# Adding the key side values to the scores: from a TensorE product with ones to an addition on GpSimd

### What is the reference?

```python
scores = einsum('bthd,bshd->bhts', q, k * scale)      # q from layernorm(x), k and v from the context
scores = scores + attn_bias[:, None, None, :]          # one value for each key
scores = scores + pad[:, None, None, :]                # 0 for a valid key, -inf for a padded one
attn = softmax(scores, axis=-1)
x = x + tanh(g_xattn[0]) * (einsum('bhts,bshd->bthd', attn, v).reshape(b, sq, 512) @ out_w.T + out_b)
x = x + tanh(g_ffn[0]) * experts(layernorm(x))         # top-1 of 8, capacity 640, relu, 512 -> 2048 -> 512
```

### What does the change do?

The product of ones with the side values is taken out of the scores, for all 128 pieces. One product at set-up ("side") spreads the 154 side values over the 128 partitions, and VectorE copies them to bias_wide. In each body GpSimd adds them to the copied scores, in SBUF, block by block (add_bias), ahead of its subtraction of the maximum, and VectorE's maximum of a block now waits for that addition. Some of the orders around it change too: GpSimd's divide(1) moves ahead of scale_x, VectorE's sums(1) ahead of q_lower(1), ScalarE's gate_exponentials ahead of normalise_x, and at set-up the side values are made after the low parts of the first queries, with fewer steps.

```diff
@@ -153,7 +153,7 @@
 
 EARLY = ([("wT", 1, c) for c in range(DC)] + [("cx", b, 0) for b in range(BATCH)] + [("bias", 0, 0)]
          + [("wT", 0, c) for c in range(DC)] + [("k", m, 0) for m in range(DC)])
-LATE = ([("wT", 2, c) for c in range(DC)] + [("v", b, 0) for b in range(BATCH)] + [("gw", 0, 0)]
+LATE = ([("side", 0, 0)] + [("wT", 2, c) for c in range(DC)] + [("v", b, 0) for b in range(BATCH)] + [("gw", 0, 0)]
         + [("wT", 3, c) for c in range(DC)] + [("vb", b, r) for b in range(BATCH) for r in range(3)])
 SETUP = EARLY + LATE
 AT_SETUP = {use: n for n, use in enumerate(SETUP)}
@@ -224,7 +224,7 @@
         h2 = A("h2", [P, GT, D])
         h2T = A("h2T", [P, DC, GTOK])
         tgbo = A("tgbo", [P, D])
-        bias_parts = A("bias_parts", [P, BATCH, QK], F32R)
+        bias_wide = A("bias_wide", [P, BATCH, KEYS])
         keys = A("keys", [2, 2, BATCH])
         qmask = A("qmask", [P, QH])
         biasT = A("biasT", [P, 3 * DC])
@@ -346,6 +346,8 @@
         q_hi = sem("q_hi")
         q_ready = sem("q_ready")
         scores_ready = sem("scores_ready")
+        bias_spread = sem("bias_spread")
+        biased = sem("biased")
         max_ready = sem("max_ready")
         s_shifted = sem("s_shifted")
         exp_ready = sem("exp_ready")
@@ -683,6 +685,17 @@
             def stages(I, batch, batch1):
                 g, p = num(I), par(I)
 
+                def add_bias(t):
+
+                    if not has(I, 0):
+                        return
+                    if is_fixed(I) and g == 0 and t == 0:
+                        pool.wait_ge(bias_spread, 1)
+                    st = s[p][:, t, :].rearrange("p (h k) -> p h k", h=HEADS)
+                    pool.wait_ge(scores_ready, g * 4 + 2 * t + 2)
+                    pool.tensor_tensor(st, st, bias_wide[:, batch, :].unsqueeze(1).to_broadcast([P, HEADS, KEYS]),
+                                       ALU.add).then_inc(biased, 1)
+
                 def shift(t):
 
                     if not has(I, 0):
@@ -770,24 +783,28 @@
                             bounds_check=NE * CAP - 1, oob_is_err=False).then_inc(
                                 y_scattered if very_last else row_scattered[p2], 16)
 
-                return shift, divide, scale_x, base, count, mix, scale_row, dispatch
+                return shift, divide, scale_x, base, count, mix, scale_row, dispatch, add_bias
 
             def body(I, batch, batch1):
-                shift, divide, scale_x, base, count, mix, scale_row, dispatch = stages(I, batch, batch1)
+                shift, divide, scale_x, base, count, mix, scale_row, dispatch, add_bias = stages(I, batch, batch1)
+                add_bias(0)
+                add_bias(1)
                 shift(0)
                 shift(1)
                 divide(0)
+                divide(1)
                 scale_x()
                 base(0)
                 base(1)
                 count()
-                divide(1)
                 mix()
                 scale_row()
                 dispatch()
 
             def tail(last, after, end):
-                shift, divide, _, base, count, mix, scale_row, dispatch = last
+                shift, divide, _, base, count, mix, scale_row, dispatch, add_bias = last
+                add_bias(0)
+                add_bias(1)
                 shift(0)
                 shift(1)
                 divide(0)
@@ -798,14 +815,14 @@
                 dispatch()
                 base(1)
                 scale_row()
-                _, _, _, base, count, mix, scale_row, dispatch = after
+                _, _, _, base, count, mix, scale_row, dispatch, _ = after
                 base(0)
                 base(1)
                 scale_row()
                 count()
                 mix()
                 dispatch()
-                _, _, _, _, count, mix, _, dispatch = end
+                _, _, _, _, count, mix, _, dispatch, _ = end
                 count()
                 mix()
                 dispatch()
@@ -822,7 +839,9 @@
                 keys_lower(m)
             before, start = head_bodies(stages)
             before[2]()
-            shift, divide, scale_x, *_ = start
+            shift, divide, scale_x, *_, add_bias = start
+            add_bias(0)
+            add_bias(1)
             shift(0)
             shift(1)
             divide(0)
@@ -1022,8 +1041,8 @@
                 exponentials(1)
                 q_upper(1)
                 ctx_upper(1)
+                gate_exponentials()
                 normalise_x()
-                gate_exponentials()
 
             def tail(last, after, end):
                 pt_upper, scores_out, exponentials, _, h2T_copy, ctx_upper, _, normalise2, _, gate_exponentials = last
@@ -1234,7 +1253,6 @@
             for hh in range(QH):
                 small(dve.memset(qmask[hh * HD:(hh + 1) * HD, hh:hh + 1], 1.0))
             small(dve.memset(bias[:, :, :], PADDED))
-            small(dve.memset(bias_parts[:, :, :].bitcast(F32), 0.0))
 
             def row_stats(g, st, mv, ve, stats, var, scaled):
@@ -1264,15 +1282,6 @@
                 for b in range(BATCH):
                     small(dve.tensor_scalar(bias[:, b, :], bias[:, b, :], keys[:, 0, b:b + 1], None, ALU.add))
 
-                dve.wait_ge(consts_made, 2)
-                low = h2[0:2, 0, 0:BATCH * KEYS].rearrange("p (b k) -> p b k", b=BATCH)
-                both = bias_parts[0:2, :, 0:KEYS]
-                small(dve.tensor_copy(both, bias[0:2, :, :]))
-                small(dve.tensor_tensor(low, bias[0:2, :, :], both.bitcast(F32), ALU.subtract))
-                small(dve.tensor_scalar(both, both.bitcast(F32), ident[0:2, 0:1], None, ALU.mult))
-                small(dve.scalar_tensor_tensor(both, low, ident[0:2, 1:2], both.bitcast(F32), ALU.mult, ALU.add))
-                for hh in range(1, QH):
-                    small(dve.tensor_copy(bias_parts[0:2, :, hh * KEYS:(hh + 1) * KEYS], both.bitcast(F32)))
                 dve.sem_inc(sides_made, 1)
 
             def plan_consts():
@@ -1349,7 +1358,7 @@
                 def row_max(t):
                     if not has(I, 0):
                         return
-                    dve.wait_ge(scores_ready, g * 4 + 2 * t + 2)
+                    dve.wait_ge(biased, g * 2 + t + 1)
                     dve.tensor_reduce(mx[p][:, t, :], s[p][:, t, :].rearrange("p (h k) -> p h k", h=HEADS), AX,
                                       ALU.max).then_inc(max_ready, 1)
@@ -1492,10 +1501,10 @@
                 q_lower(0)
                 if has(I, 2):
                     stats_of_x(num(I, 2), (I[0] + 1, I[1]))
+                sums(1)
                 q_lower(1)
                 ctx_lower(1)
                 gate()
-                sums(1)
                 residual(0)
                 residual(1)
                 cumulative()
@@ -1558,10 +1567,16 @@
                     if m:
                         keys_low(m - 1)
                 keys_low(DC - 1)
-                sides()
                 q_lower(0)
                 q_lower(1)
+                sides()
                 stats_of_x(1, (0, 1))
+                n = AT_SETUP[("side", 0, 0)]
+                dve.wait_ge(setup_full, n + 1)
+                dve.tensor_copy(bias_wide[:, :, :], sbank(n)[:, 0:BATCH * KEYS].rearrange(
+                    "p (b k) -> p b k", b=BATCH)).then_inc(bank_free[n % SETUP_BANKS], 1)
+                dve.wait_ge(bank_free[n % SETUP_BANKS], n // SETUP_BANKS + 1)
+                dve.sem_inc(bias_spread, 1)
                 _, row_max, _, _, sums, xnT_lower, q_lower, *_ = start
                 row_max(0)
                 row_max(1)
@@ -1708,6 +1723,10 @@
                     pe.wait_ge(key_sides_loaded, 16 * N_KEY_SIDES)
                     pe.transpose(bank[:, 3 * DC:3 * DC + P], b1_rows, ident[:, :])
                     last = pe.transpose(bank[:, 0:3 * DC], bias_rows, ident[0:3 * DC, 0:3 * DC])
+                elif what == "side":
+                    pe.wait_ge(sides_made, 1)
+                    last = pe.matmul(bank[:, 0:BATCH * KEYS], ones[0:1, :], few[0:1, 200:200 + BATCH * KEYS],
+                                     start=True, stop=True)
                 elif what == "gw":
                     pe.wait_ge(sides_loaded, 16 * N_SIDES)
                     for m in range(DC):
@@ -1797,7 +1816,6 @@
                         if is_fixed(I) and g == 0:
                             pe.wait_ge(kb_done, DC)
                             pe.wait_ge(kb_hi, QH * DC)
-                            pe.wait_ge(sides_made, 1)
                             pe.wait_ge(consts_made, POOL_CONSTS)
                     if is_fixed(I) and g == 1 and t == 0:
                         for n in range(len(SETUP) - SETUP_BANKS, len(SETUP)):
@@ -1810,10 +1828,8 @@
                         pe.wait_ge(scores_ready, g * 4 + (2 * t + q - 1))
                     for mm in range(2):
                         m = 2 * q + mm
-                        pe.matmul(sc[q][:, mm, 0:QK], ones_r[:, :], bias_parts[:, batch, :],
```

(4 more changed lines are left out.)

### Where does the old version spend its time?

How to read it: one execution, slowest core, us unless ns; L and a number is a source line. 1 busy time by engine, 2 the same in 40 slices (tenths; PEclk the granted TensorE clock), 3 DMA queues, 4 the chain that set the end, 5 groups by cost and what they waited for, 6 DMA issues and landing times.

```text
span 1155.9 us, 20379 instructions
## 1 busy us (share of the span) xinstructions
PE 1088.1 (94%) x6864; PEld 990.0 (86%) x6864; DVE 685.4 (59%) x1196; ACT 523.9 (45%) x810; POOL 319.9 (28%) x401
## 2 busy tenths in 40 slices
PE   6889999999999999849999999999999999999996
PEld 5689999999999998637888889988989999998885
DVE  4477777777777777634346653356633453335773
ACT  5465555666666655432334543226423322333541
POOL 4335666666666666420001000010000010001000
PEclk9989999999999999959999999999999999999998
DMA  9841222222222211232326552227452224224640
GB/s 335 292 146 56 74 74 74 91 74 73 81 79 76 81 60 46 98 111 101 128 75 211 175 160 71 91 100 246 145 166 74 75 89 155 74 74 176 218 139 17
DMA packets 66316, 135.18 MB, mean 117 GB/s; under 512 B 4011, under 2 KB 4153, under 8 KB 66165
## 3 DMA queue, kind: packets, MB, share of 16 engines
q1 hardware_dynamic: 61269, 120.31, 30.6%
q0 software_dynamic: 4720, 12.83, 2.9%
q10 hardware_dynamic: 176, 0.07, 0.0%
HBM read 101.42 MB, written 34.49 MB: 118 GB/s over the span
## 4 chain that ended last, share of the span: by engine, by line
PE 86%; issue 3%; DVE 3%; ACT 2%; POOL 1%; DMA 1%; ACTq 0%; DVEq 0%; POOLq 0%; SPq 0%
PE sc L1766 12%; PE sc L1768 12%; PE sc L1767 12%; PE acc L1766 12%; PE acc L1768 11%; PE acc L1767 11%; PE tp L1788 4%; PE sc L1813 2%; PE tp L1828 1%; PE tp L1768 1%; PE tp L1767 1%; PE tp L1766 1%; PE tp L1866 1%; PE tp L2040 1%; ACT ctxTh L968 1%
## 5 line engine op out<-in xcount | busy, mean ns | idle before, releaser
L1140 ACT ACTIVATE hid<-sc,b1T 128x320 f32<-128x320 f32 (+2 forms) x169 | 88.2, 524 | 316.6 <-PE sc L1768 240.2
L845 POOL DMA_INDIRECT out_dram<-xr x27 | 27.0, 1000 | 613.2 <-DVE xr L1669 607.6
L1610 DVE CAST hidT1h<-hid 128x256 fp32r<-128x256 f32 (+2 forms) x64 | 24.6, 385 | 141.7 <-ACT hid L1140 136.2
L692 POOL TENSOR_TENSOR s<-s,mx 128x1232 f32<-128x1232 f32 x32 | 72.4, 2263 | 46.9 <-DVE mx L1353 46.8
L701 POOL TENSOR_TENSOR s<-s,rden 128x1232 f32<-128x1232 f32 x32 | 72.1, 2254 | 32.3 <-DVE rden L1402 32.3
L1766 PE MATMUL acc<-xnTl,WqTh 128*128 128x256 f32 x256 | 74.8, 292 | 1.6 <-DVE xnTl L1410 1.6
L1768 PE MATMUL acc<-xnTh,WqTh 128*128 128x256 f32 x256 | 72.3, 283 | 0.0
L1767 PE MATMUL acc<-xnTh,WqTl 128*128 128x256 f32 x256 | 72.3, 282 | 0.0
L1610 DVE CAST hidT0h<-hid 128x256 fp32r<-128x256 f32 (+2 forms) x64 | 24.9, 390 | 78.8 <-ACT hid L1140 78.7
L930 ACT ACTIVATE PT0h<-tp 128x512 fp32r<-128x512 f32 x48 | 28.5, 595 | 83.1 <-PE tp L1788 83.0
L1766 PE MATMUL sc<-hBT0l,W11h 128*128 128x320 f32 (+2 forms) x192 | 61.7, 322 | 1.7 <-ACT hid L1140 1.5
(11 more groups left out here) (295 smaller groups left out, 3646.8 us busy)
## 6 DMA issues: line engine op xcount, KB each, us to landing
raw_w<-in_L_ffn_w_dram SPq DMA_DIRECT2D x64, 1024.0 KB, 6.6
dispatched_rows<-row SPq DMA_DIRECT2D x1, 10320.0 KB, 33.8
xr<-dispatched_rows SPq DMA_DIRECT2D x7, 1290.0 KB, 8.4
x_in<-in_x_dram SPq DMA_DIRECT2D x16, 512.0 KB, 4.8
row<-in_x_dram SPq DMA_DIRECT2D x16, 512.0 KB, 3.7
out_dram<-row SPq DMA_DIRECT2D x16, 512.0 KB, 2.8
raw_w<-in_L_xattn_Wkv_w_dram SPq DMA_DIRECT2D x2, 1024.0 KB, 9.1
b2b<-in_L_ffn_b_dram SPq DMA_DIRECT2D x8, 256.0 KB, 4.5
```

What stands on the lines that cost most here:

```text
L692: pool.tensor_tensor(st, st, mx[p][:, t, :].unsqueeze(2).to_broadcast([P, HEADS, KEYS]), ALU.subtract).then_inc(s_shifted, 1)
L845: pool.indirect_dma_start(out_flat, bass.IndirectOffsetOnAxis(ap=xr[odd][:, b, C_TOK:C_TOK + 1].bitcast(I32), axis=0), xr[odd][:, b, 0:D], ...
L1140: act.activation(dst, up_out(j, k, h, alone), ACT.Relu, bias=b1T[:, bass.ds(col + j, 1)]).then_inc(hid_made, 2 // parts_of(k))
L1610: dve.tensor_copy(hi, hid_of(j, k)).then_inc(hid_hi, 1)
```

### How fast was the old version?

| | |
|---|---|
| median of 3 runs (lowest to highest) | 1161.72 us (1158.61 to 1162.26) |
| profiled execution, its span | 1157.66 us, 1155.9 us |
| busy over the span | PE 94%, DVE 59%, ACT 45%, POOL 28% |
| PE busy from 230 to 330 us, inside the attention loop | 99.23 of 100 us, granted clock 1.00 |
| PE from 27 to 30 us, and from 31 to 33 us | not busy at clock 1.00, and busy throughout at clock 0.50 |
| busy from 230 to 330 us, other engines | DVE 78.68, POOL 65.25, ACT 62.59 us |

### What did the forecast say?

TensorE, almost never idle, was taken to bound the attention loop. From 1161.7 us, plus 50 (turn of x), 15 (clock) and 4 (last group), less 1 (start), came 1230 us, range 1198 to 1248 us.

### Did it help?

| | before | after |
|---|---|---|
| median (lowest to highest), us | 1160.16 (1157.62 to 1162.26) | 1264.32 (1263.24 to 1271.0) |
| span of the profiled execution, us | 1155.9 | 1261.5 |
| busy: PE, DVE, ACT, POOL, us | 1088.1, 685.4, 523.9, 319.9 | 1106.5, 688.3, 528.6, 399.5 |

What follows compares the result with a forecast made beforehand.

Steps and rivals of the forecast that it cites:

- Eight products go, 1.1 us a body: TensorE's scores in the attention loop: eight products of ones fewer per body save 1.1 us, 18 us over 16 bodies.
- its other side, 1145 us: Attention loop: dispatch leaves GpSimd free or x's turn finds its bank; 18 us saving stands; faster by over 0.3%: chance 0.08.
- The turn of x comes 4.2 us later: Attention loop: addition after GpSimd's dispatch delays maximum, low part and second-half turn of x by 4.2 us; twelve bodies, 50 us.
- The clock costs up to 1.7 us a body, 15 us in all: Attention loop: after idling, TensorE's clock falls to 0.50, costing 1.7 us more per body, up to 20 us; 15 us taken.
- The last group adds 4 us, for its softmax: Last group's softmax: nothing covers GpSimd there, so the change adds 4 us.
- The start gains 1 us: Start of the kernel: shorter set-up and fewer products gain about 1 us.
- GpSimd and VectorE have room for the rest: Attention loop: beyond the delayed turn of x, both engines can take the remaining work; no time was put down.

### Why was the prediction wrong?

It said 1230 us with a range to 1248 us; the kernel took 1264.32 us. The direction and the main mechanism held, their sizes did not. In the profiled executions 105.6 us came on top, 37.6 us more than the 68 us of the forecast sum. The loop lost 85.1 us instead of 65, which is 20.1 us of them and mostly the clock; the start lost 5.8 us instead of gaining 1, the last groups 7.1 us instead of 4, and the experts 7.6 us where the forecast had nothing.

**The cause of the loss.** GpSimd's addition stands ahead of VectorE's row maximum and behind GpSimd's dispatch of an older group (its indirect transfers to the experts). VectorE works in order, and behind the maximum stands a subtraction of 0.7 us, PT1l, the low part of a block of turned probabilities. It frees the PSUM bank that TensorE needs to transpose the second half of x (the turn of x). So it waits with the maximum, and TensorE stands idle for 5.0 us in the middle of its attention products, in the twelve of fourteen loop bodies that have a dispatch. Then its clock is 0.50 for some 4 us of work. A body goes from 27.2 to 34.2 us. With the additions left out and all else as after the change the loop took 396.5 instead of 467.0 us; with the additions kept, and the maxima and the first exponential and sums moved behind most of what TensorE needs, 433.4 us. By the runs, a typical body is made up of:

| part | us a body | shown by |
|---|---|---|
| eight products of ones less | -0.2 | 27.0 us without additions and with the old orders of the softmax steps, 27.2 us before |
| TensorE's wait | +4.8 | 31.8 us with 40 thrown-away products in the idle time, the old orders and the clock at 1.00 throughout, 27.0 us without additions |
| the clock | +2.3 | 34.1 us with the idle time left empty, 31.8 us with it filled |
| the changed orders | +0.1 | 34.2 us with them, 34.1 us without |

The twelve bodies with a dispatch took 409.4 us instead of 327.4 us, which is 82.0 of the 85.1 us that the loop lost. The rows on the clock and the orders are differences between single executions and cannot be moved to other kernels as fixed costs: over the loop the changed orders cost 3.7 us with the idle time empty, 21.0 us with it filled, and 14.7 us without additions. The Trainium skill, page "PSUM — Partial Sum Buffer", section "Engine vs sequencer instructions", says that the queues of ScalarE, VectorE and GpSimd are strict FIFO. The trace agrees: PT1l started at 310.75 us, right behind the maximum, although PT1h, the upper part that it is made from, was ready at 305.68 us.

**Eight products go, 1.1 us a body.** The durations were right and the conclusion was wrong. A product starts 0.14 us before the next one, but the stretch of TensorE's scores (first turned probabilities to first turn of x) only went from 6.40 to 5.72 us, since TensorE now waits within it for PT0l, another low part (0.36 us in the body looked at). More went in small waits later: with the additions left out and the old orders a typical body took 27.0 us, before 27.2 us. So most of the products' time was time in which TensorE would have waited anyway. Over the loop even the rest was gone, 381.8 us against 381.9 us, as three bodies had a slow stretch of the clock and took 1.2 to 1.4 us more than before. The forecast sum did not use the saving, but its other side, 1145 us, did, and that was never to be had.

**The turn of x comes 4.2 us later.** Right in its cause, a little small: 50 us were put down for twelve bodies, and 4.8 us a body make 58 us. The turn of x moved from 0.2 to 4.8 us behind the dispatch, 4.6 us. The addition took 2.59 us, not the 2.27 us of the subtraction of the same size from which it was priced. That the dispatch counts was right too: with the addition cut to one head (0.3 us instead of 2.6 us) TensorE still waited 2.83 us. In the first two bodies of the kernel after, which have additions and no dispatch, it waited 1.51 and 1.25 us. It takes both to make 5.0 us.

**The clock costs up to 1.7 us a body, 15 us in all.** The mechanism held, that TensorE's clock falls to 0.50 behind the new wait, but the term was too small by half: 15 us were forecast for the loop, and 2.3 us a body (34.1 us with the idle time empty less 31.8 us with it filled, both with the old orders) make 28 us. This is the largest miss of the sum. It was sized from one slow stretch of 3 us; in the loop such stretches took 4 us of work (311.5 to 315.3 us), and 5.4 us (342.2 to 347.6 us) in the kernel with only the old orders put back. The Trainium skill, page "TensorE: Matmul & The Clock Gate", section "HAM oscillation — how this bites in real kernels", describes a kernel in which a wait in every tile makes every next tile start cold. The trace agrees: a clock of 0.50 from 311.5 to 315.3 us behind a wait of 5.02 us, in body after body.

**The last group adds 4 us, for its softmax.** It added 7.1 us, and for the same reason as the bodies: the transposition of h2 waited 4.0 us for PT1l, and then the clock was 0.50 from 551.7 to 561.7 us.

**The start gains 1 us.** It lost 5.8 us. The first score did come earlier (27.6 instead of 30.3 us), but there too both row maxima stand ahead of xnT_lower on VectorE. They wait for additions that start at 40.1 us, because the product that spreads the side values runs only at 39.1 us, behind the first scores, and TensorE waits 5.57 us for xnTl, before 1.57 us. The clock was 0.50 for 17 us of the start, before for 7 us. The reasoning that was used for the loop was not applied to the start.

**GpSimd and VectorE have room for the rest.** Right in busy time: in the twelve bodies, 409.4 us, GpSimd was busy for 268.3 us and VectorE for 261.8 us. Wrong if it means that nothing else waits for them. With the row maxima, the first exponential and the first sums moved behind most of what TensorE needs, the whole still took 1231.73 us, 1.0618 times the time before, and TensorE waited 2.45 us in a body for a low part of the queries. Moving the first maximum alone behind the low parts only moved the wait: from the second turn of x to the sixth turn of the probabilities, 4.57 us instead of 5.0 us, and 1274 us in all.

**What stays open.** The experts took 7.6 us more, and no part of the change acts there. From the last routing step to the end the kernels that leave nothing out took 651.6 us (before) to 661.6 us (first maximum moved behind the low parts), in no order that fits an edit: 653.5 us and 659.2 us stand among them as well. In the kernel after, TensorE's clock was 0.50 from 895.7 to 899.1 us and from 923.0 to 926.5 us, inside the experts, where the kernel before has no such stretch; at half the clock that is some 3.5 us of the 7.6 us, by an estimate from these rows. Why the clock fell there, and the rest, was not traced. Open too is why bodies come to 34.1 or 34.2 us in four kernels whose waits and slow stretches differ: the kernel after, the one with its idle time filled, the one with the first maximum moved and the one with the old orders.

### What carries over to other kernels?

Before a step of an off-path engine is made longer, ask not how busy it is (GpSimd was at 28%) but what stands behind its consumer in an in-order list, and what stands ahead of the step itself: here a 2.6 us addition behind a dispatch held up a 0.7 us subtraction that freed a bank, and TensorE paid 4.8 us a body. Add the clock to every new wait of some microseconds in a stretch that had none, 2.3 us a body here. And price a product that goes by what TensorE would do in its place: 1.1 us of products a body was worth 0.2 us, for most of their time had covered small waits.

### What did the runs show of the hardware?

- The clock fell without a long wait. With the idle time filled it went to 0.50 after a wait of 0.90 us and sixteen gate products of 8 columns, and in the kernel with the idle time filled and the old orders it went down at about 387.5 us where the longest wait just before was 0.24 us, also right after those small products. In the loop of the kernel before it stayed at 1.00 behind the same products and a wait of 0.25 us. No run tells what made the difference.
- Once down, it stayed down while TensorE worked: with the softmax steps moved back in the lists it was 0.51 from 339 to 346 us, of which TensorE was busy 6.70 us, the first 3.58 us of it with the sixteen gate products.
- On 128x1232 float32, GpSimd's subtraction of the maximum and its product with the reciprocal, each with one value repeated over 77 neighbours, both took 2.25 us; its addition of a row of 77 values repeated over 16 heads took 2.59 us. No run separates the addition from the way its row is repeated.
